# Audio-tower kernel: prefix sums from tokens summed by tile, values four units behind the scores, turn back in the attention banks

## The diff under test

- The prefix is projected from tokens: VectorE sums the turned tokens of each tile (three reductions) and scans the sums over the tiles; six matmuls with a copy of the value weights spread to the attention's layout give the prefix by dimension at once. VectorE adds a table of key counts and writes it to SBUF. The matmuls with `steps`, the copy `pref` and the matmuls at the head of the pass are gone, and two copies of ScalarE with them.
- In the passes of batches 0 to 2 the values run four units behind the scores, and the squares have six homes; the two new ones lie in a stretch of the area into which the second-layer weights are loaded later. That load waits until the pass of batch 2 has used its weights. The last pass keeps four homes and two units.
- The turn back of the attended rows writes the attention banks in place of the first ring bank, so that the next pointwise product does not wait for its copy.

```diff
--- before.py
+++ after.py
@@ -122,8 +122,10 @@
 
             return score_banks[u % (3 if b < B - 1 else 2)]
 
-        def squares(u):
-            return prob[:, u % 4, :, 0:unit_width(u)]
+        def squares(b, u):
+            home = u % homes(b)
+            area = prob[:, home, :, :] if home < 4 else spare[:, home - 4, :, :]
+            return area[:, :, 0:unit_width(u)]
 
         def point_banks(b):
             return (ring[0][:, :, :], ring[1][:, 0, :]) if b != 1 else (upper[:, 0:2, :], upper[:, 2, :])
@@ -131,7 +133,7 @@
         def turn_bank(b):
             return ring[b % 2] if b < B - 1 else ring[0]
 
-        back_bank = ring[0][:, :, :].rearrange("p c n -> p (c n)")[:, 0:N + N // 2]
+        back_bank = upper[:, 0:2, :].rearrange("p c n -> p (c n)")[:, 0:N + N // 2]
 
         ring4 = [r[:, :, :].rearrange("p a (b n) -> p (a b) n", b=2) for r in ring]
 
@@ -148,10 +150,12 @@
         wo = sb("wo", [P, 2, D])
         ident = sb("ident", [P, P])
         tri_strict = sb("tri_strict", [P, P])
-        tile_id = sb("tile_id", [P, NT])
-        pref = sb("pref", [P, HG * P])
+        wv_apart = sb("wv_apart", [P, 2, HG * P])
+        key_counts = sb("key_counts", [P, HG * NT])
+        x_tiles = sb("x_tiles", [P, 2, NT])
+        x_up_to = sb("x_up_to", [P, 2, NT])
+        carry = sb("carry", [P, 2, NT])
         prefT = sb("prefT", [P, HG, NT])
-        steps = sb("steps", [P, NT, NT])
         ones = sb("ones", [P, P])
         rev = sb("rev", [P, E])
         thr = sb("thr", [P, SLOT_TILES + 1])
@@ -172,7 +176,12 @@
         at += 4 * P
         even_s, odd_s = (w2[:, at + P * i:at + P * i + P] for i in range(2))
         at += 2 * P
+        spare = w2[:, at:at + 4 * N].rearrange("p (a h n) -> p a h n", a=2, h=2)
+        at += 4 * N
         assert at <= E * HC * D
+
+        def homes(b):
+            return 6 if b < B - 1 else 4
 
         def of_parity(ap, h):
 
...
@@ -401,7 +409,7 @@
         CONV = [(wdw, "w_dw"), (vec2, "vec2"), (ident, "ident")]
         FRONT = [(wpw, "w_pw"), (dft_c, "dft_c"), (cos_n, "cos_n"), (sin_n, "sin_n")]
         ATTN = [(gamma, "gamma"), (beta, "beta"), (wqk, "wqk"), (wv, "wv"),
-                (wo, "wo"), (kmask, "kmask"), (tile_id, "tile_id"), (pref, "pref"), (steps, "steps"), (ones, "ones")]
+                (wo, "wo"), (kmask, "kmask"), (wv_apart, "wv_apart"), (key_counts, "key_counts"), (ones, "ones")]
         MOE = [(tri_strict, "tri_strict"), (rev, "rev"), (thr, "thr"), (tidx, "tidx"), (wgm, "wgm"),
                (wvrow, "wvrow"), (bvcol, "bvcol"), (onecol, "onecol"), (scale3, "scale3"), (token_row, "token_row"),
                (b1t, "b1t"), (slot_ids, "slot_ids"), (empty_id, "empty_id")]
@@ -495,6 +503,7 @@
             order(front, project, attend)
             sp.wait_ge(row_done, B)
             sp.wait_ge(conv_done, 2 * B)
+            sp.wait_ge(av_done, NU * (B - 1))
             sp.dma_start(w2[:], t["w2"]).then_inc(s_w2, 16)
 
             def store_rows(b):
@@ -584,9 +593,9 @@
                 for n in range(NU):
                     pool.wait_ge(sq_done, NU * b + n + 1)
                     if len(UNITS[n][1]) == 1:
-                        diag, heads = squares(n)[:, :, 0:P], [[0, PAIR]]
+                        diag, heads = squares(b, n)[:, :, 0:P], [[0, PAIR]]
                     else:
-                        diag = squares(n).rearrange("p h (k n) -> p h k n", n=P)[:, :, ::2, :]
+                        diag = squares(b, n).rearrange("p h (k n) -> p h k n", n=P)[:, :, ::2, :]
                         heads = [[0, PAIR], [0, 2]]
                     nc.gpsimd.affine_select(diag, diag, heads + [[1, P]], ALU.is_ge, minus_one,
                                             base=0, channel_multiplier=-1).then_inc(p_ready, 1)
@@ -647,18 +656,13 @@
                     turned(1)
                 if b == 0:
                     act.wait_ge(s_wa, 16 * len(ATTN))
-                act.wait_ge(pt_done, b + 1)
-                if b > 0:
-                    act.wait_ge(ot_copied, HG * b)
-                nc.scalar.activation(prefT[:].rearrange("p g t -> p (g t)"), misc[:, 480:480 + HG * NT], ACT.Copy
-                                     ).then_inc(pt_copied, 1)
                 for n in range(NU):
                     act.wait_ge(s_done, NU * b + n + 1)
                     if n == 0 and b > 0:
                         act.wait_ge(wo_done, b)
-                    if n >= 4 or b > 0:
-                        act.wait_ge(av_done, NU * b + n - 3)
-                    nc.scalar.activation(squares(n), score_bank(b, n)[:, :, 0:unit_width(n)], ACT.Square,
+                    if n >= homes(b) or b > 0:
+                        act.wait_ge(av_done, NU * b + n - homes(b) + 1)
+                    nc.scalar.activation(squares(b, n), score_bank(b, n)[:, :, 0:unit_width(n)], ACT.Square,
                                          bias=ones[:, 0:1], scale=0.25).then_inc(sq_done, 1)
                     if b == B - 1 and n == 11:
                         exponents(0)
@@ -671,6 +675,7 @@
                     copy_taps(1)
                 if b > 0:
                     act.wait_ge(v_done, b)
+                    act.wait_ge(x_summed, b)
                 for c, part in enumerate((xT_long, xT_short)):
                     act.wait_ge(xt_done, 2 * b + c + 1)
                     nc.scalar.activation(part, ring[0][:, c, 0:N >> c], ACT.Copy).then_inc(xt_copied, 1)
@@ -697,10 +702,6 @@
                                      ACT.Copy).then_inc(v_copied, 1)
                 if b == B - 1:
                     turned(0)
-                act.wait_ge(pre_done, b + 1)
-                nc.scalar.activation(pref[0:NT, :].rearrange("p (h d) -> p h d", d=QUAD)[:, :, 0:HR],
-                                     misc[0:NT, 2 * P:2 * P + HG * HC4].rearrange("p (h d) -> p h d", d=HR), ACT.Copy
-                                     ).then_inc(pre_copied, 1)
                 if b > 0:
                     turned_back(b - 1)
 
@@ -863,6 +864,26 @@
                                         att[g % 2].rearrange("p (t n) -> p t n", n=P),
                                         prefT[:, g, :, None].to_broadcast([P, NT, P]), ALU.add).then_inc(ot_copied, 1)
 
+            def sum_tiles(b):
+
+                dve.wait_ge(xt_copied, 2 * b + 2)
+                if b > 0:
+                    dve.wait_ge(pt_done, b)
+                st.mark(V.tensor_reduce(x_tiles[:, 0, :], xT_long.rearrange("p (t n) -> p t n", n=P), AX, ALU.add))
+                for h in range(2):
+                    st.mark(V.tensor_reduce(x_tiles[rows_of(h), 1, 2 * h:2 * h + 2],
+                                            xT_short[rows_of(h), :].rearrange("p (t n) -> p t n", n=P), AX, ALU.add))
+                st.settle()
+                V.tensor_tensor_scan(x_up_to[:].rearrange("p c t -> p (c t)"), carry[:].rearrange("p c t -> p (c t)"),
+                                     x_tiles[:].rearrange("p c t -> p (c t)"), 0.0, ALU.mult, ALU.add
+                                     ).then_inc(x_summed, 1)
+
+            def count_keys(b):
+
+                dve.wait_ge(pt_done, b + 1)
+                V.tensor_tensor(prefT[:].rearrange("p g t -> p (g t)"), misc[:, 480:480 + HG * NT], key_counts[:],
+                                ALU.add).then_inc(pt_copied, 1)
+
             def normalise(b):
                 layernorm(lambda i: y[:, i, :], lambda i: y[:, i, :])
                 if b == 0:
@@ -884,7 +905,10 @@
                 if b == 0:
                     convolve(1, (0,))
                 if b == 1:
+                    sum_tiles(0)
                     convolve(2)
+                    dve.wait_ge(s_wa, 16 * len(ATTN))
+                    count_keys(0)
                 if b >= 2:
                     add_attended(b - 2)
                     normalise_again(b - 2)
@@ -898,7 +922,9 @@
 
             def project(b):
                 if b > 0:
+                    sum_tiles(b)
                     divide(b - 1)
+                    count_keys(b)
                 if b == B - 1:
                     add_attended(b - 1)
                     normalise_again(b - 1)
@@ -1091,6 +1117,9 @@
             st.mark(nc.vector.memset(pooled_s[:, N // 2:], 0.0))
             st.mark(nc.vector.memset(xin[rows_of(0), 1, HALO - 2:HALO], 0.0))
             st.mark(nc.vector.memset(xin[rows_of(1), 1, HALO - 2 + S:HALO + S], 0.0))
+            st.mark(nc.vector.memset(x_tiles[:], 0.0))
+            st.then(nc.vector.memset(carry[:], 1.0))
+            st.mark(nc.vector.memset(carry[:, 1, 0:1], 0.0))
             st.mark(nc.vector.memset(odd[:, 0, 0:1], 0.0))
             st.mark(nc.vector.memset(odd_s[rows_of(0), 0:1], 0.0))
             nc.vector.memset(gh[:, 0, D:D + NC], 0.0).then_inc(gh_zeroed, 1)
@@ -1334,7 +1363,6 @@
                     pe.wait_ge(tap_sums_copied, 2)
                 if b > 1:
                     pe.wait_ge(gh_copied, 2 * b)
-                    ahead(pe, back_copied, b - 1)
                     pe.wait_ge(y_done, b)
```

(49 more changed lines are left out.)

## The program it belongs to

```python
# per batch and head, q, k, v: 512 x 16
q, k = taylor_exp(q), taylor_exp(k)            # [1, x / 2, x^2 / (4 sqrt 2)]
kv = cumsum(k[..., None, :] * v[..., :, None], axis=2)
num = einsum('bhlD,bhldD->bhld', q, kv)
den = einsum('bhlD,bhlD->bhl', q, cumsum(k, axis=2)) + 1e-12
y = (num / den[..., None]) @ Wo.T
```

## The kernel as it stood

| what | value |
|---|---|
| time, median of 3 (lowest, highest) | 422.3 us (422.19, 423.77) |
| the profiled execution: its own time, its span | 422.88 us, 421.1 us |
| TensorE busy | 365.9 us, 87% of the span |
| VectorE, ScalarE, GpSimd busy | 272.2, 149.8, 108.0 us |
| chain that ended last, by engine | PE 63%, DVE 17%, ACT 6%, issue 6%, DMA 3%, POOL 3% |
| scores (line 1494), busy in ring banks and in the upper bank | 44.2 and 17.4 us |
| values (line 1510), busy; idle before, most of it for line 591 | 35.1 us; 11.8 us |
| squares (line 661), busy; masks (line 591), busy | 51.9 us; 41.2 us |
| mean granted TensorE clock | 0.931 of full speed |

### Profiler output for the unedited kernel

One profiled execution on the slowest core, in us unless ns is written; L12 is line 12 of the kernel. 1 busy time (PEld: TensorE's weight loads), 2 busy tenths in 40 slices (PEclk: granted clock), 3 DMA queues, 4 the chain that ended last, 5 costly groups with the idle time before them and its releaser, 6 DMA issues.

```text
span 421.1 us, 7868 instructions
## 1 busy us (share of the span) xinstructions
PE 365.9 (87%) x2752; PEld 258.3 (61%) x2753; DVE 272.2 (65%) x858; ACT 149.8 (36%) x299; POOL 108.0 (26%) x141
## 2 busy tenths in 40 slices
PE   7996799889898898978998998889799999998273
PEld 4482277336383364743675536788698999887251
DVE  5699995960387993896033388747456556665883
ACT  1001021773116832077433461454334433341000
POOL 1079000430004410043101243301544433431100
PEclk9999889999998999999996899989999999999555
DMA  8668303000000000095003002210421121113504
GB/s 273 191 187 305 101 0 100 2 4 2 0 2 0 2 2 1 2 382 168 2 0 90 0 2 76 80 34 9 154 64 51 47 54 46 44 53 55 170 3 149
DMA packets 21571, 30.58 MB, mean 73 GB/s; under 512 B 9876, under 2 KB 18132, under 8 KB 21028
## 3 DMA queue, kind: packets, MB, share of 16 engines
q1 hardware_dynamic: 17812, 24.02, 17.8%
q0 software_dynamic: 2208, 5.29, 4.3%
q10 hardware_dynamic: 1520, 0.86, 0.7%
HBM read 24.20 MB, written 5.96 MB: 72 GB/s over the span
## 4 chain that ended last, share of the span: by engine, by line
PE 63%; DVE 17%; ACT 6%; issue 6%; DMA 3%; POOL 3%; DVEq 1%; ACTq 0%; POOLq 0%
PE upper L1660 10%; PE ring L1494 6%; PE upper L1510 6%; PE ring L1646 6%; ACT probs L661 4%; PE ring L1401 4%; PE ring L1650 4%; POOL probs L591 3%; PE ring L1407 2%; PE upper L1566 2%; PE upper L1573 2%; PE ring L1382 1%; PE upper L1330 1%; PE ring L1461 1%; PE ring L1345 1%
## 5 line engine op out<-in xcount | busy, mean ns | idle before, releaser
L591 POOL TENSOR_SCALAR_AFFINE_SELECT probs<-probs 128x256 f32<-128x256 f32 (+1 forms) x72 | 41.2, 575 | 171.0 <-ACT probs L661 170.3
L661 ACT ACTIVATE probs<-ring,ones 128x768 f32<-128x768 f32 (+1 forms) x54 | 51.9, 993 | 24.2 <-PE ring L1494 16.9
L743 ACT ACTIVATE probs<-ring,qk 128x128 f32<-128x128 f32 x138 | 38.1, 377 | 55.3 <-PE ring L1650 33.1
L1660 PE MATMUL upper<-w,probs 128*128 x276 | 51.3, 337 | 2.6 <-DVE probs L1128 1.8
L1660 PEld LDWEIGHTS upper<-w,probs 128*128 128x128 f32 x276 | 45.5, 194 | 4.9 <-issue 4.6
L1494 PE MATMUL ring<-qk 32*128 32x512 f32 (+3 forms) x276 | 44.2, 534 | 3.1 <-ACT probs L661 3.1
L1510 PE MATMUL upper<-probs,va 128*32 128x512 f32 (+3 forms) x384 | 35.1, 461 | 11.8 <-POOL probs L591 11.8
L607 POOL DMA_INDIRECT ffn_by_token<-probs,target x23 | 23.0, 999 | 70.6 <-DVE probs L1136 63.5
L792 DVE SCALAR_TENSOR_TENSOR wide<-w,wdw,wide 128x1024 f32<-128x1024 f32 (+1 forms) x36 | 36.7, 1071 | 0.4
L1494 PEld LDWEIGHTS ring<-qk 32*128 32x128 f32 x276 | 20.4, 198 | 25.4 <-ACT probs L661 20.7
L1646 PE MATMUL ring<-xsT,qk 128*128 128x128 f32 x276 | 35.5, 279 | 0.6 <-DVE qk L1115 0.6
(11 more groups left out here) (337 smaller groups left out, 643.8 us busy)
## 6 DMA issues: line engine op xcount, KB each, us to landing
w<-in_w SPq DMA_DIRECT2D x1, 4608.0 KB, 14.7
w1a<-in_w1a SPq DMA_DIRECT2D x1, 3072.0 KB, 10.2
w<-in_x SPq DMA_DIRECT2D x4, 512.0 KB, 3.8
w<-in_x SPq DMA_DIRECT2D x8, 256.0 KB, 5.0
w1b<-in_w1b SPq DMA_DIRECT2D x1, 1536.0 KB, 14.6
tokens<-x_all SPq DMA_DIRECT2D x4, 384.0 KB, 8.7
x_all<-ffn_by_token SPq DMA_DIRECT2D x4, 384.0 KB, 5.2
wide<-scores_linear SPq DMA_DIRECT2D x1, 1024.0 KB, 5.1
```

The costliest lines, as they stand in the source:

```text
L591: nc.gpsimd.affine_select(diag, diag, heads + [[1, P]], ALU.is_ge, minus_one, base=0, channel_multiplier=-1).then_inc(p_ready, 1)
L661: nc.scalar.activation(squares(n), score_bank(b, n)[:, :, 0:unit_width(n)], ACT.Square, bias=ones[:, 0:1], scale=0.25).then_inc(sq_done, 1)
L743: nc.scalar.activation(hT[slot][:, c, :], ring[slot][:, c % 2, P * (c // 2):P * (c // 2) + P], ACT.Gelu_apprx_tanh, bias=b1_col[slot][:, c ...
L1660: last = nc.tensor.matmul(att[2][:, 0:D], hT[slot][:, c, :], w2[:, bass.ds((e * HC + c) * D, D)], start=(c == 0), stop=(c == HC - 1))
```

## A guess before measuring

It took TensorE, waiting in a chain with ScalarE's squares and GpSimd's masks, as the bound, and VectorE in batch 1. Gains 4.4 + 0.8 + 2.4 + 1.9 = 9.5 us, 8.5 kept, gave 413.8 us, range 409.5 to 418.5.

## Timing with the edit

The kernel now needs 1.6% less time.

| | before | after |
|---|---|---|
| time, median (lowest, highest) | 422.51 us (422.19, 423.77), 4 runs | 416.66 us (414.12, 419.63), 4 runs |
| ratio to before, 95% interval | | 0.9843 [0.9807, 0.9879] |
| the profiled execution: its own time, its span | 422.88 us, 421.1 us | 414.12 us, 412.3 us |
| TensorE busy | 365.9 us, 87% | 366.2 us, 89% |
| VectorE, ScalarE, GpSimd busy | 272.2, 149.8, 108.0 us | 278.0, 147.3, 107.2 us |

The kernel became faster by 5.85 us or 1.6%, inside the range given. Ratios and their intervals leave out executions that took over 1.5% longer than the fastest of the same kernel, while medians and means take all of them. The profiled execution is the fastest of the four after the change; it gained 8.8 us. The difference between 8.8 and 5.85 is a part of what has to be explained.

The account below looks back on a forecast made before the run.

Parts of the forecast that it names:

- the same: Whole kernel: the outcome that its time is neither faster nor slower, chance 0.08, against 0.88 for faster and 0.04 for slower.
- The lag of four units: Attention passes of batches 0 and 2: values find their squares masked, so most of 3.7 us idle goes; 2.2 us each.
- the start of a pass: Attention pass: four score units run ahead of the first squares and three banks fill, keeping some 1.5 us idle.
- Batch 1 bounded by VectorE: Pass of batch 1: a shorter pass runs into VectorE's last sums, added after the next convolution; gain 0.8 us, no more.
- The prefix: Head of each pass: prefix projection leaves, 0.65 us in three batches, 1.15 in the last; 2.4 us without batch 1's share.
- The turn back of the attended rows: Pointwise product: no longer waits 0.96 us for the copy of the turned rows, twice; 1.9 us.
- The later load of the second-layer weights: Second-layer weights: they load later, but well ahead of their use; no cost in the sum.
- The clock: Attention passes other than batch 1's: granted about 0.8, they lose some 4 us each; about 425 us; slower had chance 0.04.
- waits that return: Whole kernel: the allowance that lowered the summed gain of 9.5 us to 8.5 us.

## Looking back

### Why the prediction was right, and which of its terms were not

What was forecast: 413.8 us, 8.5 us faster, with a sum of 9.5 us from four terms. Measured: 416.66 us, 5.85 us faster (ratio 0.9843 [0.9807, 0.9879]). The time lies in the range given, 409.5 to 418.5, but a gain of 1.6% is under the 2% that would count as faster; "the same", given a chance of 0.08, is what came. The main cause of the outcome is in two parts. The change took about 10 us of waits and matmuls off TensorE's path: span times mean granted clock, which is what the span would be at the full clock if all of it scaled, fell from 393.8 us (47 runs) to 383.7 us (14 runs). And TensorE was granted half clock for longer: the rest of the span rose from 28.4 to 32.7 us, which gave back 4.3 us. The two together are the 5.8 us of the time. With one part undone at a time, span times clock rose by 4.5 us (the lag), 2.7 (the prefix) and 1.4 us (the turn back), 8.6 of the 10.1 us; the remaining 1.5 us is not assigned to a part.

- **The lag of four units (the values that far behind the scores), forecast at 2.2 us in each of batches 0 and 2: right in kind, 1.7 us in size, and near by two errors.** TensorE's values had waited 11.8 us in all for GpSimd's masks; with the lag undone alone, 9.7 us of such waits came back in three passes, and the passes of batches 0 and 2 took 22.3 us in place of 20.6, all at the full clock. The forecast took 3.7 us of idle time and kept 1.5 us of it for the start of a pass. In fact only 0.56 us of idle time are left, as the wait for the first squares takes about 0.5 us in each of these passes. But TensorE's busy time rose by 1.0 us (19.05 to 20.07 in batch 0, with the lag as the only difference), since the scores of two units no longer run side by side, and the forecast had nothing for that.
- **Batch 1 bounded by VectorE, forecast at 0.8 us, the prefix included: right in its mechanism, somewhat low.** The pass itself became 3.05 us shorter by the lag (23.61 to 20.56 us), but the turning of the attended rows then waited 2.5 us for sums that stand behind the next batch's convolution in VectorE's order, so 0.5 us were left of the lag. The 0.65 us of prefix matmuls at the head of the pass came on top: the forecast had them inside the bound, but with the old prefix put back the wait was 2.5 us as well. With two of the seven taps of that convolution left out the wait was gone and the stretch took 27.58 in place of 30.13 us.
- **The prefix, forecast at 2.4 us: right.** With the old prefix put back, span times clock rose by 2.7 us. The six new matmuls took 1.24 us where the four of the old summing took 1.48; three more at the head of each pass are gone. VectorE's new sums took 1.7 us per batch without holding TensorE. Of the 4.90 us that VectorE had to spare in batch 0, 1.23 were left where TensorE kept its full clock, and 4.48 in a second trace, in which TensorE was slower ahead of that place (0.85).
- **The turn back of the attended rows in the attention banks in place of the first ring bank, forecast at 1.9 us: right by the waits.** Undone alone, the two waits of the pointwise product, 1.9 us, came back; span times clock rose by 1.4 us.
- **The later load of the second-layer weights, forecast as free: nearly right.** The stretch from the end of the last pass to the first down projection took 21.18 us with the late load and 20.43 before, both at clock 1.00.
- **The clock: the step that was missed.** The forecast kept 1 us for waits that return and named a lower clock only as the way to a slower kernel, and only for the attention passes. In fact it came in part and in other places as well. The trace of the fastest run after the change shows it: at the first scores of the last pass it was 13.1 us ahead of the kernel before. Some 3.5 us of that are half clock that the trace before had, by an estimate from its stretches (0.92 for 22.4 us ahead of the first pass, 0.93 for 24.7 us in the pass of batch 1); the other 9.6 us are what the sum of 9.5 us had said. By the first down projection it was 8.9 us ahead, since the stretch between took 24.76 us at clock 0.84 in place of 20.43 at 1.00. In a second trace of the same kernel the half clock lay ahead of the first pass (0.85), in the pass of batch 1 (0.92) and ahead of the experts (0.88), and the span was 419.6 in place of 412.3 us. So the sum of work was good, and that the time stayed inside the range owes something to luck, as nothing in it allowed for 4.3 us of clock.

What lowers the clock is not settled. Denser passes alone are not it: with the old prefix the passes are as dense (20.76 us, TensorE busy 20.09) and the rest is 29.6 us. The kernels whose rest is above 32 us are the two that have both the 2.5 us pause in batch 1 and all the new thin matmuls (four columns each) behind it: the changed one (32.7) and the one with the turn back in the ring (37.2). Without the pause (lag of two again 29.5, two taps of the last convolution left out 27.5, 18 matmuls on zeros put into the pause 28.0) or without most of the thin matmuls (old prefix 29.6, prefixes of one group of heads only 29.8) the rest is near that of the kernel before, 28.4. This is an association over eight kernels on three chips, with a scatter of 2.0 to 3.5 us from run to run. It leaves the 4.5 us between the two kernels above 32 unexplained, which differ in the turn back alone. In the one trace with the pause filled the clock still fell behind it, and the stretches of half clock change place from run to run. The Trainium skill, in "TensorE: Matmul & The Clock Gate", Part 1, says that the throttled state is the default and that activity releases it. These runs agree in so far as filling or removing a pause went with less half clock. The trace with the pause filled does not fit so simply: there the clock fell to 0.66 although TensorE had been at work in 5.41 of the 6 us ahead of it.

So a part of the change can have no effect in the time though its work is shown stage by stage: with the lag of two the kernel took 418.5 us and with the old prefix 417.5, beside 417.6 for the whole change (419.3 on the chip of the other two).

### What to carry to other kernels

Where an engine waits for a chain of two others, let its consumer run further behind, and then look at once which other engine's order binds next: here one stretch of the three had its gain taken by a convolution that stood ahead of the sums TensorE needed. Add up such a forecast from stretches at the full clock, and then allow for the clock on its own: compare stretches of two traces only where the granted clock is the same, and take several runs, since kernels that differ little in their work differed here by up to 9.7 us in half clock, more than the 5.85 us that the change gained. And do not count idle time as gain one for one: here 3.15 us of it went and the pass became 2.18 us shorter, as matmuls that had run side by side no longer did.

### What was not expected of the hardware

Kernels that differ by a wait, a lag or a few small matmuls had, in the mean of their runs, between 27.5 and 37.2 us of span beyond span times mean clock. One and the same kernel ran between 411.45 and 423.52 us, while its stretches at clock 1.00 repeated to 0.01 us (20.63 us twice for the pass of batch 0, 20.56 us twice for that of batch 2).
